# Picking node rows with two rounded 4-byte parts instead of three bf16 parts, and more picked tiles a step

## What was changed

The node values are split into two parts of the rounded 4-byte float type (a rounded copy, and the difference) where there were three bf16 parts, and the one-hot columns are built in the same type, so that a tile takes 14 matmuls. In layer 0, after the first eight steps, 4 and 3 tiles are picked in turn (12.5 gathers a step on average); in layer 1 two tiles (14 gathers), in two PSUM banks. The parts are stored with the 14 lanes innermost, so that the sum over lanes reads adjacent values. The saved columns double in tiles and in bytes of each value. Buffers are placed anew to make room.

```diff
+ROUNDED = 2
 KCH = BASES // 4
 BIG = 3.0e38
 EPS = 1e-5
 PRE = 8
 AHEAD = 4
-HOT = 3
-HOTS = (2, 3, 3, 3)
+HOT = 4
+FIRST_HOTS = (2, 3, 3, 3)
+HOTS = (4, 3)
 EARLY1 = 2
 EARLY_TILES = EARLY1 * SLOTS - 4
 FIRST_HOT1 = 6
 LAST_HOT1 = STEPS - 2
 FEW_HOT = STEPS - 5
-PIECES = {1: (2, 4), 2: (5, 8), 3: (7, 12)}
-COLD1 = SLOTS - 1
+PIECES = {3: (7, 12), 4: (9, 16)}
+HOTS1 = (2, 2)
+PIECES1 = {1: (0, 0, 4, 8, 8, 11, 14), 2: (0, 4, 9, 14, 19, 23, 28)}
 PICK = 14
...
-PICK_WORK = PARTS * CLASSES
+PICK_WORK = ROUNDED * CLASSES
...
+    if n < PRE:
+        return FIRST_HOTS[n % len(FIRST_HOTS)]
     return HOTS[n % len(HOTS)] if n < FEW_HOT else 0
...
+def hot1_count(n):
+
+    if not FIRST_HOT1 <= n < LAST_HOT1:
+        return 0
+    return HOTS1[n % len(HOTS1)] if n < FEW_HOT else 1
...
+        class_hot = [rounded(f"class_hot{u}", [P, CLASSES, HOT, P], late_at + 4 * start)
+                     for u, start in enumerate((0, ZERO + ROW))]
...
+        x_parts = rounded("x_parts", [P, CLASSES, ROUNDED, PICK * F], early_at)
...
-        hot_bank1 = bank[5][:, 0:PICK * F]
+        hot_bank1 = [bank[b][:, 0:PICK * F] for b in (1, 5)]
+
+        def hot1_bank(s, t):
+
+            return hot_bank1[t - hot1_count(s.at)]
...
+                n = max(hot1_count(s.at), 1)
+                sp.dma_start(hot_v[s.at][:, 0:n * CLASSES * P].rearrange("p (c t n) -> p c t n", c=CLASSES, t=n),
+                             class_hot[s.slot(2)][:, :, HOT - n:HOT, :].bitcast(fp32)).then_inc(hot_saved[s.slot(2)], 16)
 
             def hot_load(s):
 
-                wait_step(sp, s, hot1_done, lag=2, more=-FIRST_HOT1)
-                sp.dma_start(hot1[:, s.slot(2), :, :].rearrange("p c n -> p (c n)"), hot_v[s.at]
-                             ).then_inc(hot1_in[s.slot(2)], 16)
+                wait_count(sp, s, hot1_done, hot1_before(s.at - 1))
+                sp.dma_start(hot1(s).rearrange("p c t n -> p (c t n)").bitcast(fp32),
+                             hot_v[s.at][:, 0:hot1_count(s.at) * CLASSES * P]).then_inc(hot1_in[s.slot(2)], 16)
...
-                for k in range(COLD1 if has_pick(s) else SLOTS):
+                for k in range(SLOTS - hot1_count(s.at)):
...
-                    link(dve.tensor_copy(x_parts[:, c, 0, :], x_cls[:, c, :]))
-                elif n == 1:
-                    link(dve.tensor_tensor(x_rest[0], x_cls[:, c, :], x_parts[:, c, 0, :], ALU.subtract))
-                elif n == 2:
-                    link(dve.tensor_copy(x_parts[:, c, 1, :], x_rest[0]))
-                elif n == 3:
-                    link(dve.tensor_tensor(x_rest[1], x_rest[0], x_parts[:, c, 1, :], ALU.subtract))
+                    if c == CLASSES - 2:
+                        dve.wait_ge(prep_out, 32)
+                    link(dve.tensor_copy(lanes_last(x_parts[:, c, 0, :]), x_cls[:, c, :, :]))
                 else:
-                    dve.tensor_copy(x_parts[:, c, 2, :], x_rest[1]).then_inc(parts_ready, 1)
+                    dve.tensor_tensor(lanes_last(x_parts[:, c, 1, :]), x_cls[:, c, :, :],
+                                      lanes_last(x_parts[:, c, 0, :]), ALU.subtract).then_inc(parts_ready, 1)
...
-                size = [P, PICK, F]
+                size = [P, F, PICK]
                 u = tile_slot(s, t)
                 wait_step(dve, s, lane_ready)
                 wait_count(dve, s, hot_done, tile_count(s, t) + 1)
                 wait_count(dve, s, hot_ready, tile_count(s, t) - 1)
-                dve.tensor_tensor(picks[:, u], hot_bank[u].rearrange("p (h f) -> p h f", f=F),
-                                  bc(lane_hot[:, t, :], size, 2), ALU.mult).then_inc(hot_read, 1)
+                dve.tensor_tensor(picks[:, u], hot_bank[u].rearrange("p (f h) -> p f h", f=F),
+                                  bc(lane_hot[:, t, :], size, 1), ALU.mult).then_inc(hot_read, 1)
                 wait_count(dve, s, hot_read, tile_count(s, t) + 1)
                 dve.tensor_reduce(xg0[:, s.slot(PRE), SLOTS - hot_tiles(s) + t, :],
-                                  picks[:, u].rearrange("p h f -> p f h"), AX.X, ALU.add).then_inc(hot_ready, 1)
+                                  picks[:, u], AX.X, ALU.add).then_inc(hot_ready, 1)
...
+                n = hot1_count(s.at)
+                size = [P, n, PICK]
+                dve.tensor_tensor(lane_hot[:, 0:n, :], bc(lane_id[:, :], size, 1),
+                                  bc(lane_v[:, s.at, HOT - n:HOT], size, 2), ALU.is_equal).then_inc(lane1_ready, 1)
...
+            def mask_hot(s, t):
+
+                size = [P, F, PICK]
                 wait_step(dve, s, lane1_ready, more=-FIRST_HOT1)
-                wait_step(dve, s, hot1_done, more=-FIRST_HOT1)
-                dve.tensor_tensor(picks1, hot_bank1.rearrange("p (h f) -> p h f", f=F),
-                                  bc(lane_hot[:, 0, :], size, 2), ALU.mult).then_inc(hot1_read, 1)
-
-            def add_hot(s):
-
-                wait_step(dve, s, hot1_read, more=-FIRST_HOT1)
-                dve.tensor_reduce(xg1[:, s.slot(2), SLOTS - 1, :], picks1.rearrange("p h f -> p f h"), AX.X,
+                wait_count(dve, s, hot1_done, hot1_before(s.at) + t + 1)
+                dve.tensor_tensor(picks1[:, t], hot1_bank(s, t).rearrange("p (f h) -> p f h", f=F),
+                                  bc(lane_hot[:, t, :], size, 1), ALU.mult).then_inc(hot1_read, 1)
+
+            def add_hot(s, t):
+
+                wait_count(dve, s, hot1_read, hot1_before(s.at) + t + 1)
+                dve.tensor_reduce(xg1[:, s.slot(2), SLOTS - hot1_count(s.at) + t, :], picks1[:, t], AX.X,
                                   ALU.add).then_inc(hot1_ready, 1)
 
             def products(s, a, b):
@@ -1311,11 +1337,11 @@
 
             def step1(s):
                 behind, ahead, later = s.plus(-1), s.plus(1), s.plus(2)
-                if has_pick(ahead):
-                    mask_hot(ahead)
+                for t in range(hot1_count(ahead.at)):
...
+                    add_hot(ahead, t)
...
-                    for q in range(PARTS):
+                    for q in range(ROUNDED):
                         last_ = pe.matmul(hot_bank[tile_slot(s, t)],
                                           class_hot[s.slot(2)][:, c, HOT - hot_tiles(s) + t, :], x_parts[:, c, q, :],
-                                          start=c == 0 and q == 0, stop=c == CLASSES - 1 and q == PARTS - 1)
+                                          start=c == 0 and q == 0, stop=c == CLASSES - 1 and q == ROUNDED - 1)
...
+                if hot1_count(s.at + 1) == len(hot_bank1):
+                    wait_count(pe, s, hot1_read, hot1_before(s.at + 1) + 1)
...
-            def hot_rows(s, a, b):
-
-                if a == 0:
-                    wait_in_hot = (s.earlier(2) - FIRST_HOT1 // 2 + 1) * 16
-                    wait_count(pe, s, hot1_in[s.slot(2)], wait_in_hot)
-                    wait_step(pe, s, query_ready, lag=1)
+            def hot_rows(s, piece):
+
+                each = CLASSES * ROUNDED
+                a, b = PIECES1[hot1_count(s.at)][piece:piece + 2]
                 for n in range(a, b):
-                    c, q = divmod(n, PARTS)
-                    last_ = pe.matmul(hot_bank1, hot1[:, s.slot(2), c, :], h_parts[q][:, c, :],
-                                      start=n == 0, stop=n == CLASSES * PARTS - 1)
-                if b == CLASSES * PARTS:
-                    last_.then_inc(hot1_done, 1)
+                    t, rest = divmod(n, each)
+                    if n == 0:
+                        wait_in_hot = (s.earlier(2) - FIRST_HOT1 // 2 + 1) * 16
+                        wait_count(pe, s, hot1_in[s.slot(2)], wait_in_hot)
+                    if rest == 0 and t < hot1_count(s.at) - 1:
+                        wait_step(pe, s, comp_ready, each=2, lag=1)
+                    elif rest == 0:
+                        wait_step(pe, s, query_ready, lag=1)
+                    c, q = divmod(rest, ROUNDED)
+                    last_ = pe.matmul(hot1_bank(s, t), hot1(s)[:, c, t, :], h_parts[q][:, c, :],
+                                      start=rest == 0, stop=rest == each - 1)
+                    if rest == each - 1:
+                        last_.then_inc(hot1_done, 1)
...
+                if pick:
+                    hot_rows(later, 0)
                 messages(s, 0)
                 coef(s, 10)
                 messages(s, 1)
                 if pick:
-                    hot_rows(later, 0, 6)
+                    hot_rows(later, 1)
                 coef(s, 11)
                 coef(s, 12)
                 if more and not turns_last:
                     if picked_early(ahead):
                         pe.wait_ge(comp_ready, 2 * (ahead.at + 1))
                     find_key(ahead)
+                if pick:
+                    hot_rows(later, 2)
                 coef(s, 13)
                 if pick:
-                    hot_rows(later, 6, 11)
+                    hot_rows(later, 3)
                 coef(s, 14)
                 if pick:
```

(98 more changed lines are left out.)

39 lines of the change are left out of this document (16 added, 23 removed).

## What the kernel has to compute

```python
def layer0(x, src, dst, edge_attr, W1, b1, W2, b2):
    e = concat([x[src], x[dst], edge_attr])
    v = relu(e @ W1 + b1) @ W2 + b2
    return maximum(segment_max(v, dst), x)

def layer1(h, weight, w_comp, self_loop, A1_w, A1_b, A2_w, A2_b, rel_emb, src, dst, etype):
    x, y = h[src], h[dst]
    msg = einsum('eb,ebo->eo', w_comp[etype], einsum('ei,bio->ebo', x, weight))
    y_hat = y @ A2_w.T + A2_b + rel_emb[etype]
    a = tanh(relu(sum((x @ A1_w.T + A1_b) * y_hat) / sqrt(32)))
    nei = segment_sum(a[:, None] * msg, dst)
    curr = h[src[last_edge_of_node]] @ self_loop
    return relu(where(in_degree > 0, nei + curr, 0))

x = layernorm(x + layer0(x, ...))
x = layernorm(x + layer1(x, ...))
```

## Where the time went without the edit

| | |
|---|---|
| time, median of 3 runs (lowest, highest) | 5697.99 us (5688.17, 5722.15) |
| time of the profiled execution, and its span | 5713.31 us, 5711.5 us |
| TensorE busy (matmuls) | 4111.4 us, 72% of the span |
| TensorE weight loads, overlapping | 1756.7 us, 31% |
| VectorE busy | 2965.8 us, 52% |
| ScalarE busy | 741.4 us, 13% |
| GpSimd busy | 3187.2 us, 56% |

### Profiler output for the unedited kernel

One profiled execution on the slowest core, in us unless ns is written; L12 is line 12 of the kernel. 1 busy time (PEld: TensorE's weight loads), 2 busy tenths in 40 slices (PEclk: granted clock), 3 DMA queues, 4 the chain that ended last, 5 costly groups with the idle time before them and its releaser, 6 DMA issues.

```text
span 5711.5 us, 58647 instructions
## 1 busy us (share of the span) xinstructions
PE 4111.4 (72%) x20387; PEld 1756.7 (31%) x20607; DVE 2965.8 (52%) x5125; ACT 741.4 (13%) x1303; POOL 3187.2 (56%) x3330
## 2 busy tenths in 40 slices
PE   5878888888888877713767776776767776777751
PEld 2434434444444333311322222222222222222211
DVE  5734444444444333334556666666666665656653
ACT  3311111111111110100011111111111111111111
POOL 6556666666666554464455555555555555555535
PEclk8989999999999888856888888888888888888875
DMA  6022233322322222310245555555555555555531
GB/s 258 19 69 72 73 73 73 73 73 66 73 71 73 64 62 60 80 40 22 50 116 126 122 127 120 125 126 121 128 119 127 124 129 118 129 122 127 124 81 30
DMA packets 516612, 540.61 MB, mean 95 GB/s; under 512 B 216227, under 2 KB 378560, under 8 KB 514144
## 3 DMA queue, kind: packets, MB, share of 16 engines
q1 hardware_dynamic: 364960, 371.51, 27.0%
q0 software_dynamic: 106432, 56.28, 6.7%
q10 hardware_dynamic: 44928, 109.07, 5.0%
HBM read 367.35 MB, written 169.13 MB: 94 GB/s over the span
## 4 chain that ended last, share of the span: by engine, by line
PE 36%; another core or an unknown queue 34%; DVE 12%; issue 10%; ACT 3%; DMA 1%; ACTq 1%; POOL 0%; DVEq 0%; SPq 0%; POOLq 0%
PE psum L1438 9%; DVE late L1271 4%; PE psum L1523 4%; PE psum L1474 4%; PE psum L1592 4%; PE psum L1532 4%; PE psum L1401 2%; PE psum L1414 1%; PE psum L1484 1%; PE psum L1561 1%; PE psum L1424 1%; PE psum L1600 1%; PE psum L1668 1%; DVE dt_ L1156 1%
## 5 line engine op out<-in xcount | busy, mean ns | idle before, releaser
L710 POOL DMA_INDIRECT rows_in<-h_dram,src_idx x1540 | 1471.4, 955 | 1240.5 <-ACT early L911 537.0
L710 POOL DMA_INDIRECT rows_in<-in_x_dram,src_idx x1392 | 1329.9, 955 | 886.1 <-issue 307.1
L1271 DVE TENSOR_TENSOR late<-late,psum 128x512 f32<-128x512 f32 x1664 | 1088.1, 682 | 884.7 <-remote 601.8
L1438 PE MATMUL psum<-early,late 128*128 128x448 bf16 x5712 | 1220.2, 365 | 163.2 <-issue 149.0
L1523 PE MATMUL psum<-comp,sel 128*128 128x512 bf16 x1461 | 595.7, 431 | 660.2 <-DVE late L1271 612.0
L1438 PEld LDWEIGHTS psum<-early,late 128*128 128x128 bf16 x5712 | 554.1, 100 | 875.9 <-issue 427.1
L1068 DVE TENSOR_TENSOR late<-psum,lane_hot 128x448 f32<-128x448 f32 x272 | 169.4, 623 | 745.1 <-issue 352.5
L1523 PEld LDWEIGHTS psum<-comp,sel 128*128 128x128 bf16 x1664 | 163.5, 103 | 1178.3 <-DVE late L1271 980.6
L1532 PE MATMUL psum<-late,basis 128*32 128x512 f32 x3328 | 480.3, 651 | 0.5 <-issue 0.5
L1592 PE MATMUL psum<-x,late 128*128 128x448 bf16 x1344 | 384.0, 356 | 0.0
L1177 DVE TENSOR_TENSOR_SCAN scan<-fresh,scan,psum 128x512 f32<-128x512 bf16 x103 | 131.8, 1280 | 408.4 <-remote 197.8
(11 more groups left out here) (157 smaller groups left out, 4427.9 us busy)
## 6 DMA issues: line engine op xcount, KB each, us to landing
late<-xs_dram SPq DMA_DIRECT2D x416, 256.0 KB
sp_in<-spread SPq DMA_DIRECT2D x208, 256.0 KB
late<-type_dram SPq DMA_DIRECT2D x104, 512.0 KB
sum_rows<-early ACTq DMA_DIRECT2D x104, 512.0 KB
spread<-late SPq DMA_DIRECT2D x16, 1664.0 KB
ea<-in_edge_t SPq DMA_DIRECT2D x104, 256.0 KB
keep<-keep_dram SPq DMA_DIRECT2D x832, 32.0 KB
max_rows<-out ACTq DMA_DIRECT2D x104, 256.0 KB
```

The costliest lines, as they stand in the source:

```text
L710: pool.indirect_dma_start(out=out, out_offset=None, in_=table, in_offset=bass.IndirectOffsetOnAxis(ap=index, axis=0), engine_sem=pool_issu ...
L1271: dve.tensor_tensor(prod[:, n % G_BUFS, :], x4[:, s.slot(2), g, :], bank[C_BANK[n]][:, :], ALU.mult).then_inc(prod_ready, 1)
L1438: last_ = pe.matmul(hot_bank[tile_slot(s, t)], class_hot[s.slot(2)][:, c, HOT - hot_tiles(s) + t, :], x_parts[:, c, q, :], start=c == 0 an ...
```

## Forecast, written ahead of the run

The prediction took layer 0 to be bound by TensorE and summed -180 us (layer 0), -40 (early picks) and +70 (layer 1) to -150, giving 5550 us, with a range of 5400 to 5720.

## On the chip

Change in run time: +0.86%.

The changed kernel takes 5739.16 us (median of 10 runs, 5718.64 to 5785.26) for 5688.77 us of the kernel before (10 runs, 5675.31 to 5722.15): a ratio of 1.0086, with a 95% interval of 1.0058 to 1.0114. It is 0.9% slower, where 2.6% faster was forecast.

A forecast was written before the change was run, and what follows sets the result against it.

The forecast's parts named there:

- Layer 0 is bound by TensorE, GpSimd doesn't take over: Layer 0: TensorE works 17.2 us of each 20 us step; GpSimd's busy 12.6 us a step become 11.9; about 180 us saved.
- A rounded matmul streams like a bf16 one: Layer 0 picking: 49 matmuls a step take 10.5 us instead of 12.4, 1.9 us less, about 180 us over 96 steps.
- the forecast's rival of half the fp32 time (0.45 us): Picking matmuls: 0.45 us each, layer 0 gains 9 us a step, layer 1 about 5, about 7000 us; slower by over 1%: 0.16.
- VectorE's building grows by about 2 us a step and doesn't matter: Layer 0 column building: 4-byte results add about 2 us a step, but VectorE is busy only 8 of 20 us.
- The 28 early picks: Early picks ahead of layer 0's regular steps: they lose 196 matmuls, about 40 us saved.
- Layer 1 gets 70 us longer: Layer 1: 28 picking matmuls a step for 21, +1.5 us, half hidden: +0.75 us over 94 steps; fewer gathers buy nothing directly.
- The sum, 5550 us: Whole kernel: -180 - 40 + 70 = -150 us gives 5550 us; faster by over 1% had chance 0.71.

## Review

### Why the prediction was wrong

The main cause is the rhythm of GpSimd's gathers in layer 0, which the prediction left out. While gathers are issued one after another without a pause (a run), TensorE's completion signals that fall some us into the run reach the other engines late: in one round, at 1900 us, ScalarE starts 19 us after the modelled end of the matmul that it needs, 28.1 us at most in the changed kernel, and the signals mostly come 3 to 4.6 us after the last gather of a long run. TensorE then stands idle, since its next matmuls need what ScalarE makes of those results. The program breaks the runs by waits on TensorE's progress every four gathers; but these allow GpSimd a lead over TensorE that grows through the layer until GpSimd catches up with the loads of its indices. From then on it waits for indices (286.2 us in 16 waits between 1600 and 2400 us) and then fetches 16 to 28 tiles in one go. The changed kernel was fully in this state at about 1500 us, the kernel before only at about 1800 us.

With one number changed, so that the allowed lead is 1.3 steps shorter and the pauses stay, the changed kernel's layer 0 fell from 2172.2 to 1886.1 us and the kernel to 0.9582 of the kernel before; the kernel before with the same number gained only 106 us in layer 0 and came to 0.9841. So the layer's +79 us splits into 101 us that the change gains at equal pacing and 286 - 106 = 180 us that it loses to the late signals. (The two kernels with the short lead ran on a chip on which the kernel before is 0.9% faster, so some 20 us of the 286 and of the 106 are the chip's; the difference isn't touched by that.) The split is arithmetic, but ScalarE's wait from the modelled end of TensorE's matmul to its own start, added up over the layer's 104 steps, bears it out: the short lead took 293 us of it from the changed kernel and 116 from the kernel before, a difference of 178 us. That it is the pauses, and not the length of the lead or the waits for indices, was shown by keeping the short lead and pausing only once a step: no wait for indices came up to 2100 us, and yet layer 0 went back up to 2190.1 us. Of these 304 us ScalarE's wait makes up 172; the rest isn't placed. Without any pacing layer 0 took 2732.6 us.

The kernels also tell when the state sets in. By the pacing's own formula, the lead that it allows rises from 5.8 steps at step 12 to 8.5 at step 97 in the changed kernel, and from 5.3 to 8.2 in the kernel before. GpSimd's first wait of over 1 us for indices came where this lead was 7.28 to 7.35 steps: at step 59 (1340 us) in the changed kernel and also with its two parts in bf16, at step 74 (1681 us) in the kernel before, and at step 62 (1415 us) with the changed type and the tile counts of before. With the short lead the formula stays at or below 7.22 from step 12 to the end, and there is one such wait, of 1.4 us, in the changed kernel and none in the kernel before. The allowance of 120 units of TensorE's work buys more steps when a step has fewer units (75 after the change for 84 before), so the change itself made the kernel reach that lead earlier.

Point by point:

- *Layer 0 is bound by TensorE, GpSimd doesn't take over, so the layer gets 180 us shorter.* This is the step that failed: the layer got 79 us longer. Busy time was compared (12.6 and 11.9 us a step of GpSimd against TensorE's 17.2), but what counts here of GpSimd isn't its busy time: it is when it pauses. The prediction took TensorE's rate from 800 to 1600 us, where it was busy 340 of 400 us, and carried it over the whole layer. The later stretch of the kernel before already showed that steps aren't uniform, with TensorE busy only 303 of 400 us at a granted clock of 0.85:

```profile
2000.00:2400.00 400.00, 303.28 (x1377) 137.23 (x1375) 140.64 (x273) 41.40 (x68) 204.00 (x216) 0.85 0.26 63
```

- *A rounded matmul streams like a bf16 one, 1.9 us less a step, 180 us.* Half right. The type does run at nearly the bf16 rate, 0.236 us for 0.214; the forecast's rival of half the fp32 time (0.45 us) didn't come. But 49 matmuls of 0.236 us are 11.6 us for 12.4, 0.8 us less a step and not 1.9, or some 80 us over the layer. With pacing made equal, 101 us were measured. The Trainium skill (TensorE: Matmul & The Clock Gate, section Weight-path perf modes) states that the fast weight load is on for 128 weights whose input dtype is not FP32. In these traces a 128x128 weight load took 100 ns in bf16 and 198 ns in the rounded type, which is near the 149 to 205 ns of plain fp32 loads of that size in the kernel before.
- *VectorE's building grows by about 2 us a step and doesn't matter.* A build instruction takes 450 ns for 311 before, with more tiles in it, and the sum over adjacent lanes 620 ns for 926. With two bf16 parts in place of the rounded ones the build was 344 ns and the kernel 0.9931 of the kernel before for 1.0086: at this pacing the type as a whole (matmuls, builds, bytes) costs about 1.5%, but it doesn't cause the falling off of layer 0, which stayed.
- *The 28 early picks, with 196 matmuls fewer, save 40 us.* The stretch between the layers fell by 16 us.
- *Layer 1 gets 70 us longer, since a gather less buys nothing.* Wrong in its sign: layer 1 fell from 2664.7 to 2612.3 us. With one tile a step and 15 gathers, and only 14 matmuls, it took 2674.6 us; with two tiles, 14 gathers and 28 matmuls, 2612.3. So TensorE's added matmuls are hidden, and a gather less seems to count. VectorE's products waited 386.6 us for late signals of TensorE where they had waited 563.6, and TensorE's granted clock from 3800 to 4300 us rose from 0.84 to 0.91. That the fewer gathers are what lets the signals through there as well fits the finding of layer 0, but no run took a gather away without adding a pick, so for layer 1 it is argued and not shown.
- *The sum, 5550 us.* At equal pacing the change gives 5401.76 for 5554.94 us, -2.8%, close to the -2.6% that was forecast. That is luck in good part: the terms were -101 us for layer 0, -14 between the layers and -47 for layer 1, where -180, -40 and +70 were forecast.

The clock follows this in the round at 1900 us of the changed kernel, and doesn't lead it. There the signal of matmuls that should end at 1910.6 us is overdue already when the granted clock falls to the lower level, at 1915.8 us, after TensorE had stood idle from 1912.9 to 1915.3; TensorE then runs nothing from 1916.8 to 1930.9 us, and the clock is back at the higher level at 1936.3 us. The stretch 1600 to 2000 us is granted 0.82 on average, between the levels of 1.2 and 2.4 GHz, and 0.92 in the kernel with the shorter lead, where TensorE works more.

Open: by what path a run of gathers holds TensorE's signals back. The runs show when the signals come, and not what they pass on their way.

### What to carry to other kernels

Where one engine is paced by another, a change to either one's work per step changes the pacing too. Work out the lead that the pacing allows at each step, retune it, and compare a change at a well paced setting, here 2.8% better at a shorter lead and 0.9% worse at the old one. Ahead of a forecast, look at a stage in slices and not in its best stretch; a step time that drifted within a stage of uniform work was here a rhythm between engines, which no sum of instruction times gave. In the timeline, look for several engines that start within 0.1 us of each other after a long wait: here the signal had come late, and the engine that had paused just before it was the one to look at.

### What the hardware showed that was not expected

- TensorE's signals came late while GpSimd issued gathers without a pause: 19 us in a round of the changed kernel at 1900 us, where ScalarE and the sync queue start 3.8 us after the last of 21 gathers. Over steps 8 to 98 of layer 0 in the two kernels and the six variants of them, ScalarE's wait was 0.15 us on average where no run was under way (263 steps, at most 2.6) and 11.9 us where the matmul ended 8 us or more into a run (221 steps, at most 33.4). The modelled end of a matmul was then no sign of when its result was known. The Trainium skill (Perfetto Trace Analysis, section Per-instruction lifecycle: what the profiler-reported window actually captures) states that the travel of a semaphore lies outside the profiled window of an instruction. The trace agrees: these 19 us lie in the window of no matmul.
- A matmul of 448 columns in the rounded 4-byte type took 0.236 us for 0.214 in bf16, though its operands have twice the bytes and its weight load took 198 ns for 100.
- 32 sums over 14 adjacent values took 620 ns in one instruction, for 926 ns with the same values 32 apart.
